# A fused attention and mixture layer: splits, early maxima and final projections are put in another order, and the early maxima rotate over three PSUM banks

**Profiler page.** How to read it: one execution, slowest core, us unless ns; L and a number is a source line. 1 busy time by engine, 2 the same in 40 slices (tenths; PEclk the granted TensorE clock), 3 DMA queues, 4 the chain that set the end, 5 groups by cost and what they waited for, 6 DMA issues and landing times.

```text
span 852.8 us, 24636 instructions
## 1 busy us (share of the span) xinstructions
PE 820.7 (96%) x8492; PEld 365.3 (43%) x8492; DVE 759.8 (89%) x1473; ACT 617.0 (72%) x808; POOL 319.1 (37%) x542
## 2 busy tenths in 40 slices
PE   5889999898999999999999999999999999999996
PEld 3455566244434434344444344444343443444454
DVE  6797776787999999999999999999999999999922
ACT  5675555234788788878888788787887888888873
POOL 1354444243333433334334333333333333343341
PEclk9899999899999999999999999999999999999999
DMA  5257222200111111111111111111111111111012
GB/s 175 69 144 202 74 75 75 74 1 1 41 42 42 41 43 42 49 53 51 46 40 40 40 40 40 40 40 40 40 40 49 54 48 45 40 40 40 2 39 62
DMA packets 42037, 46.02 MB, mean 54 GB/s; under 512 B 7516, under 2 KB 30812, under 8 KB 41992
## 3 DMA queue, kind: packets, MB, share of 16 engines
q1 hardware_dynamic: 41992, 45.43, 19.6%
HBM read 30.33 MB, written 14.68 MB: 53 GB/s over the span
## 4 chain that ended last, share of the span: by engine, by line
PE 89%; DVE 5%; issue 2%; ACT 2%; DMA 1%; POOL 0%; POOLq 0%; SPq 0%; DVEq 0%; ACTq 0%
PE psum L1325 33%; PE psum L450 21%; PE psum L1293 17%; PE psum L774 3%; PE psum L760 2%; PE psum L766 2%; PE psum L796 2%; PE psum L719 1%; PE psum L736 1%; PE psum L1361 1%; PE psum L1336 1%; DVE res L975 1%; PE psum L746 1%; PE psum L528 1%; ACT probs L1432 1%
## 5 line engine op out<-in xcount | busy, mean ns | idle before, releaser
L487 DVE TENSOR_REDUCE negmax<-psum 128x1 f32<-128x512 f32 x976 | 590.2, 681 | 10.1 <-PE psum L450 10.0
L1432 ACT ACTIVATE probs<-psum 128x1024 f32<-128x1024 f32 x512 | 497.5, 1022 | 128.6 <-PE psum L1293 128.6
L1256 POOL TENSOR_TENSOR probs<-probs,factor 128x256 f32<-128x256 f32 x256 | 187.1, 731 | 390.9 <-ACT probs L1432 390.8
L1325 PE MATMUL psum<-probs,v_stage 128*32 128x256 f32 x4096 | 325.2, 392 | 3.6 <-POOL v_stage L502 2.2
L450 PE MATMUL psum<-k_stage,q_stage 63*128 63x128 bf16 (+7 forms) x1792 | 248.5, 290 | 3.5 <-DVE negmax L472 2.6
L1293 PE MATMUL psum<-q_stage,k_stage 63*128 63x128 bf16 (+7 forms) x1792 | 218.0, 288 | 2.8 <-issue 1.4
L450 PEld LDWEIGHTS psum<-k_stage,q_stage 63*128 63x128 bf16 (+1 forms) x1792 | 111.3, 94 | 160.5 <-issue 88.1
L1325 PEld LDWEIGHTS psum<-probs,v_stage 128*32 128x32 f32 x4096 | 82.0, 108 | 120.1 <-issue 109.6
L1293 PEld LDWEIGHTS psum<-q_stage,k_stage 63*128 63x128 bf16 (+1 forms) x1792 | 81.0, 94 | 114.7 <-ACT probs L1432 87.7
L678 POOL TENSOR_TENSOR hid<-relu 128x512 f32<-128x512 f32 x32 | 41.2, 1302 | 79.1 <-ACT relu L916 78.7
L908 ACT ACTIVATE relu<-psum,bcol 128x512 f32<-128x512 f32 x32 | 22.0, 686 | 54.8 <-PE psum L766 54.7
(11 more groups left out here) (99 smaller groups left out, 468.4 us busy)
## 6 DMA issues: line engine op xcount, KB each, us to landing
k_stage<-k_parts SPq DMA_DIRECT2D x64, 192.0 KB
q_parts<-parts SPq DMA_DIRECT2D x48, 128.0 KB, 2.4
k_parts<-parts SPq DMA_DIRECT2D x48, 128.0 KB, 2.4
q_stage<-q_parts SPq DMA_DIRECT2D x64, 96.0 KB
factor<-in_factors SPq DMA_DIRECT2D x32, 128.0 KB, 2.6
k_stage<-in_k_rows SPq DMA_DIRECT2D x64, 48.0 KB
out<-acc SPq DMA_DIRECT2D x8, 256.0 KB, 2.3
q_stage<-in_const_rows SPq DMA_DIRECT2D x64, 6.0 KB
```

Source lines behind the costliest of these rows:

```text
L487: nc.vector.tensor_reduce(negmax[:, slot_of(v), j, a, h:h + 1], psum[:, bank, :], AX_X, ALU.max, negate=True).then_inc(half_used, 1)
L1256: nc.gpsimd.tensor_tensor(tile, tile, factor[:, slot], ALU.mult).then_inc(d_ready, 1)
L1325: ins = nc.tensor.matmul(y_ps[g:g + VP, cols], v_stage[:, slot, i, a, :], probs[:, (2 * i + c) % PROBS, a, cols], start=(i == 0 and begins ...
L1432: nc.scalar.activation(probs[:, n % PROBS], psum[:, bank:bank + 2, :], ACT.Exp).then_inc(e_ready, 1)
```

**Timings so far.**

- time, median of 3: 854.8 us
- profiled execution: its time / span: 854.56 us / 852.8 us
- TensorE matmul busy: 820.7 us (96%)
- VectorE busy: 759.8 us (89%)
- ScalarE busy: 617.0 us (72%)
- granted TensorE clock, 20 to 45 us / 45 to 68 us / 68 to 141 us: 0.86 / 0.93 / 1.00
- granted TensorE clock, 156 to 178 us / 178 to 198 us / 837 to 853 us: 0.84 / 1.00 / 0.88
- VectorE busy, 45 to 68 us: 21.62 us
- TensorE busy, 68 to 141 us / 215 to 806 us: 73.00 us / 588.28 us
- row sum of the last 16 tiles, on VectorE: 2.30 us

**Computes.**

```python
x  = L0_attn_x                                   # (4, 1024, 128) f32
xn = layernorm(x)
# attention: 16 heads of 8, every key seen by every query
scores = einsum('bhtd,bhsd->bhts', q, k) / sqrt(8) + slopes[:, None, None] * minimum(s - t, 0)
attn   = (softmax(scores) @ v) @ W_proj + b_proj          # q, k, v = split(xn @ W_qkv + b_qkv)
# experts: 8 low-rank variants of one feed-forward (128 -> 512 -> 128), the top two by gate
for e in range(8):
    gate  = (top_i == e).sum(-1) * top_v.sum(-1)
    inter = xn @ wi.T + bi + (xn @ lora_A[e].T) @ lora_B[e].T
    ffn  += gate * (relu(inter) @ wo.T + bo)
return x + attn + ffn
```

**Change tried.** The early halves rotate over banks 1, 2 and 5 instead of 2 and 5, and TensorE may be three ahead of the reductions instead of two. On VectorE the first gate sum comes before the row sum of the last tiles; the splits of chunks 1 to 6 come after the output addition of the step, and those of chunk 7 are spread over the early halves of chunk 6, one after every third. On ScalarE the high parts of chunk 1 move behind the copies of chunk 2's queries and keys. The last dense output addition goes between two reductions of the first unit. At the end, one turn and projection goes to the unit before the last, three pairs stay in the last unit, two steps or so apart, and chunks 4 and 5 go behind it, around the turning of the last group's output.

```diff
-HALF_BANKS = (2, 5)
+HALF_BANKS = (1, 2, 5)
     def first_half(pe, v, a, j, h):
-        wait(pe, half_used, n - 1)
-        max_half(pe, 0, v, a, j, h, HALF_BANKS[n % 2])
+        wait(pe, half_used, n - 2)
+        max_half(pe, 0, v, a, j, h, HALF_BANKS[n % RING])
...
+    MAXIMA_BANK = 3
+    LAST_SPLIT = {(CHUNKS - 2, 6 + 3 * n): (n // 3, n % 3) for n in range(6)}
...
         def maxima(c):
             if early(c):
+                if c == CHUNKS - 2:
+                    pe.wait_ge(vx_copied, CT * CHUNKS)
...
-                    pe.wait_ge(vx_copied, CT * CHUNKS)
-                    steps.turn_maxima(pe, 0, 0, VX_BANKS[2])
+                    steps.turn_maxima(pe, 0, 0, MAXIMA_BANK)
...
         if c == 0:
             pe.wait_ge(y_chain, CHUNKS - 1)
+            pe.wait_ge(steps.half_used, len(FIRST_HALVES) - 2)
... ScalarE
                     gate(c + 1)
-                    if c == 0:
-                        high_parts(1, 1)
...
                 copy_qk(c + 2, par)
+                if c == 0:
+                    high_parts(1, 1)
                 high_parts(c + 2, par)
... VectorE
         choose(1, 1)
+        gate_sum(0, 0)
         norms.row_sums(dve, 3)
         norms.means(dve, 3)
-        gate_sum(0, 0)
         split_qk(0, 0)
...
-                for _ in range(sum(EARLY_HALVES[c])):
+                for n in range(sum(EARLY_HALVES[c])):
                     half = next(halves)
                     steps.reduce_half(dve, *half)
+                    if (c, n) in LAST_SPLIT:
+                        split_step(CHUNKS - 1, (CHUNKS - 1) % 2, *LAST_SPLIT[c, n])
...
                 copy_products(c + 2, par)
-                if c == 0:
-                    split_qk(1, 1)
                 choose(c + 2, par)
-                split_qk(c + 2, par)
             if c + 1 < CHUNKS:
                 add_output(dve, c, par)
+            if c == 0:
+                split_qk(1, 1)
+            if c + 3 < CHUNKS:
+                split_qk(c + 2, par)
... attention
-    TURN_BANK = [4] * (EARLY + 1) + [0]
-    OUT_BANK = [5] * (EARLY + 1) + [1]
+    TURN_BANK = (4, 4, 4, 4, 2, 3, 4, 0)
+    OUT_BANK = (5, 5, 5, 5, 5, 1, 5, 1)
+    TURN_AFTER = (0, 1, 2, 3, 0, 0, 4, 0)
+    OUT_AFTER = (0, 1, 2, 3, 4, 0, 5, 6)
+    TURN_AT = {(UNITS - 2, 5): 0, (UNITS - 1, 0): 1, (UNITS - 1, 3): 2, (UNITS - 1, 6): 3}
+    PROJECT_AT = {(UNITS - 2, 7): 0, (UNITS - 1, 2): 1, (UNITS - 1, 5): 2, (UNITS - 1, 7): 3}
+    LAST_TURNS = range(len(TURN_AT), EARLY)
... TensorE, behind the last unit
+        for c in LAST_TURNS:
+            turn_heads(c)
         turn_y(LAST_GROUP, LAST_BANK)
+        for c in LAST_TURNS:
+            project(c)
         turn_heads(EARLY)
         turn_heads(EARLY + 1)
         project(EARLY)
... VectorE, first unit: add_last_output
+                if first(t, v) and i == LAG - 1 and n == SPREAD[i][0] + 2:
+                    dense.add_last_output(dve)
...
-                if i == LAG - 1 and first(t, v):
-                    dense.add_last_output(dve)
```

More of the change, by code:

```diff
@@ L471, in reduce_half @@
         dve.wait_ge(half_ready, n + 1)
-        nc.vector.tensor_reduce(negmax[:, v, j, a, h:h + 1], psum[:, HALF_BANKS[n % 2], :], AX_X, ALU.max,
+        nc.vector.tensor_reduce(negmax[:, v, j, a, h:h + 1], psum[:, HALF_BANKS[n % RING], :], AX_X, ALU.max,
                                 negate=True).then_inc(half_used, 1)
@@ L616, in dense_programs @@
     X_BANK = Y_BANK = 0
+    SECOND_X_BANK = 2
+    MAXIMA_BANK = 3
     LAST_Y_BANK = 7
@@ L640, in x_bank @@
     def x_bank(c):
-        return HALF_BANKS[0] if c == 1 else X_BANK
+        return SECOND_X_BANK if c == 1 else X_BANK
     def y_bank(c):
@@ L912, in body @@
                 if c == CHUNKS - 1 and f == 2:
-                    steps.copy_maxima(act, 0, 0, VX_BANKS[2])
+                    steps.copy_maxima(act, 0, 0, MAXIMA_BANK)
                 for k in range(2):
@@ L967, in copy_products, with split_step @@
                 nc.vector.tensor_copy(xa[:, par, n], bank[:, XA:XA + C]).then_inc(vx_copied, 1)
+        def split_step(c, par, j, k):
+            k0 = 6 * c + 3 * j
+            if k == 0:
+                dve.wait_ge(high, 2 * c + j + 1)
+                wait(dve, parts_out[par][j], 16 * NC * (c // 2))
+                nc.vector.tensor_tensor(res[:, j], proj[:, par, j], parts[:, par, j, 0], ALU.subtract).then_inc(split, 1)
+            elif k == 1:
+                dve.wait_ge(split, k0 + 1)
+                nc.vector.tensor_copy(parts[:, par, j, 1], res[:, j]).then_inc(split, 1)
+            else:
+                dve.wait_ge(split, k0 + 2)
+                nc.vector.tensor_tensor(parts[:, par, j, 2], res[:, j], parts[:, par, j, 1], ALU.subtract).then_inc(split, 1)
         def split_qk(c, par):
             for j in range(2):
[L972 to L979, removed]
+                for k in range(3):
+                    split_step(c, par, j, k)
         def wide(a):
@@ L1343, in turn_heads @@
             pe.wait_ge(y_done, 2 * ((PAIRS * (batch + 1) - 1) // RING + 1))
-            wait(pe, turn_copied, min(c, EARLY))
+            wait(pe, turn_copied, TURN_AFTER[c])
             if c == 0:
@@ L1358, in project @@
                 pe.wait_ge(turn_copied, c + 1)
-            wait(pe, out_added, min(c, EARLY))
+            wait(pe, out_added, OUT_AFTER[c])
             for n in range(CT):
@@ L1390, in body @@
                 ring_halves(t, v, i, 3)
[L1391 to L1395, removed]
+                if (v, i) in PROJECT_AT:
+                    project(PROJECT_AT[v, i])
+                if (v, i) in TURN_AT:
+                    turn_heads(TURN_AT[v, i])
         units(body, pe)
@@ L1440, in act_program @@
         act.wait_ge(turn_ready, EARLY + 1)
+        act.wait_ge(out_ready, EARLY - 1)
         nc.scalar.activation(turned[:, EARLY % 2], psum[:, TURN_BANK[EARLY]], ACT.Copy).then_inc(turn_copied, 1)
@@ L1481, in body @@
                     dve.wait_ge(y_done, 2 * (earlier(t, v) + 1))
[L1482 to L1486, removed]
+                if (v, i) in PROJECT_AT:
+                    add_projection(PROJECT_AT[v, i])
+                if (v, i) in TURN_AT:
+                    copy_turned(TURN_AT[v, i])
         units(body, dve)
+        for c in LAST_TURNS:
+            copy_turned(c)
         invert_sums(LAST_GROUP)
         norm_y(dve, nc.vector.tensor_tensor, LAST_GROUP, UNITS - LAST_GROUP * RING)
+        for c in LAST_TURNS:
+            add_projection(c)
         copy_turned(EARLY + 1)
```

**Predicted.** TensorE was taken to bound the kernel nearly everywhere, with gains only in its idle time at the edges and the slow clock after it: 3.0 + 0.5 + 4.8 + 1.0 + 3.2 = 12.5, so 842.3, stated as 843.0 us (837.0 to 851.0).

**Outcome.**

| | before | after |
|---|---|---|
| median | 852.64 us (4 runs, 849.10 to 856.56) | 841.38 us (4 runs, 840.92 to 841.93) |
| profiled execution: its time / span | 854.56 / 852.8 us | 840.92 / 839.1 us |
| TensorE / VectorE / ScalarE busy | 820.7 / 759.8 / 617.0 us | 810.2 / 768.1 / 616.0 us |

A forecast was written before the change was run, and what follows sets the result against it.

The forecast's parts named there:

- 3.0 us for the removed wait behind the gate sum: At the start: TensorE's 3.0 us wait behind a ReLU goes, since the gate sum now comes before the row sum.
- 0.5 for the output addition: At the start: the 1.9 us wait for the output addition goes, but only 0.5 us is counted as gain.
- I take all 3.0: At the start: the whole 3.0 us that TensorE stood behind a ReLU is counted as gain.
- the 1.9 us wait: At the start: TensorE's wait for the output addition, which it would meet again at the values as VectorE is busy.
- 4.8 us to moving the splits away: In chunk 6: without six splits ahead of the first early maxima, TensorE's idling and the slow clock go, 4.8 us in all.
- 2.9 of waits and 2.9 of clock less 1.0: In chunk 6: 2.9 us of waits and 2.9 of slow clock saved, 1.0 lost to splits among the maxima loading VectorE.
- Elsewhere a third bank gives nothing: TensorE is full there: Outside chunk 6: the third bank of the early halves gains 0, TensorE being already full.
- Into attention: At the first weighting's 2.2 us wait: the last output addition, moved two reductions ahead, gains 1.0 us.
- The end: In and behind the last unit: three pairs of projection and turn leave the unit, gaining 3.2 us net.
- a pair's price as 1.3 us: In the last unit: each pair of projection and turn taken out saves 1.3 us, three of them 3.9.
- The unit before takes on: In the unit before the last: the work it takes on costs 0.7 us, deducted from the end's 3.9.
- the two pairs placed there were to cost nothing: Behind the last unit: two pairs fill TensorE's waits for the last normalisation, at a cost of about nothing.

**Why the prediction was right in its total and wrong in three of its steps.**

Measured, 841.38 us against a forecast of 843.0 (837.0 to 851.0), 1.3% faster by the medians and 1.5% by the ratio on record. **The main cause:** two parts carry most of the gain. Spreading the last turns and projections is worth 5.0 us (with the old order at the end the kernel takes 846.39): a pair of them costs TensorE 1.6 us inside the last unit and fits into waits that TensorE has anyway behind it (0.92, 0.72 and 1.64 us before). The third bank of the early maxima is worth 4.5 (with two banks the kernel takes 845.90): the second score block of a pair no longer waits for a reduction, and a pair takes 0.39 us instead of 0.77. The earlier last addition is worth 2.7 by the medians (844.06) and 1.7 in the profiles, moving the splits of chunk 7 0.7 (842.11), which is within the spread, and the new order at the start costs 1.9 (with the old one 839.46). The single effects sum to 11.0. That 11.3 lie between the two medians is no proof of the sum: the third bank and the splits cover for each other, the runs of one kernel spread over 1 to 5 us, and the kernel before took 855.02 and 855.88 us when it was measured again, which makes 13.6 and 14.5.

**The clock of the kernel before** is in the difference too. Of ten of its executions eight had a mean granted clock of 0.986 and took 853.87 to 856.48 us, and two had 0.994 and took 850.67 and 850.84. The profiled one is of the first kind. Against the two others the changed kernel, at 0.995 to 0.996, gains 9.4 us, so an estimated 4 of the 13.7 us between the two profiles are slow clock that the kernel before pays in most executions and not in all. The forecast counted such a price once, in chunk 6.

**The start: wrong in sign.** The forecast took 3.0 us for the removed wait behind the gate sum and 0.5 for the output addition. Measured, TensorE is 3.2 us later at chunk 4 in the two profiles, and putting the start back gains 1.9. The failed step is "I take all 3.0". ScalarE's wait did shrink, from 3.9 to 1.8 us, but TensorE's did not go. The ReLU that had held it 2.96 us still held it 1.90, as ScalarE takes two squares ahead of that ReLU and stood 1.57 us for the row sum that they need; and VectorE's copy of chunk 2's values held it 1.58 more. TensorE still ended the value matmuls of chunk 2 some 2.5 us earlier: the granted clock from 20 to 45 us was 1.00 instead of 0.86, and 0.7 of the 2.5 it was ahead at 22 us already, as it was with the old start too.

Nor was that lead worth much. The stretch ends at a gate, a point where TensorE needs VectorE's copy of chunk 3's values, and VectorE is nearly full up to there: 21.62 us of 23 between 45 and 68 in the kernel before. TensorE's lead can only turn into waiting at that gate, whose wait grew from 0.49 to 3.72 us. The forecast saw this gate, and applied it to the 1.9 us wait alone, not to the 3.0 ahead of it.

And the gate itself moved 1.56 us later, by a chain that it had not seen. ScalarE, now early, stood 4.3 us until the store of chunk 0's key parts let go of its buffer; the gated bias queued behind it, GpSimd's addition behind that, and VectorE's first output addition stood 2.9 us. Taking the bias out from behind the store brought the kernel to 838.64 us and the gate forward by 2.86 us; with the old start the kernel takes 839.46, so this wait is about all that the new order costs. Last, idle time in one piece ahead of the gate was followed by slow matmuls behind it, on the critical path (5.36 us instead of 3.73). Before, the slow matmuls came after the 1.9 us wait, ahead of the gate, where TensorE had time to lose.

**Chunk 6: right size, wrong part.** The forecast gave 4.8 us to moving the splits away, 2.9 of waits and 2.9 of clock less 1.0; the stretch gained 5.4. (The waits in the trace of before are 2.42 and 0.21 us, and a pair of expert matmuls at full clock takes 1.13, not the forecast's 0.95, so both terms were a little high.) But with the splits back in one row and three banks, the kernel takes 842.11 us, 0.7 more, though the wait is there (2.10 us). Spread among the maxima they make VectorE late at several blocks, which costs nearly as much as the single wait. With the splits spread and two banks the stretch takes 2.86 us more. The 47.19 us of before also hold about 2.5 us of slow clock (two pairs of expert matmuls at 2.08 and one at 1.73 against 1.13), which neither kernel with only one of the two parts showed. Without them 44.7 are left, which is what the kernel with spread splits and two banks took (44.68). So by this estimate 2.5 of the 5.4 are that execution's clock and 2.9 the two parts together, and spreading the splits gives nothing without the third bank. In how many executions the clock falls here stays open.

**"Elsewhere a third bank gives nothing: TensorE is full there": wrong.** Chunk 7 gained 1.80 us, and lost them again with two banks (24.94 us, against 24.97 before). The profile of the kernel before counted TensorE as busy for all of the 18.50 us from 176 to 194.5, but the second block of a pair stood until a reduction freed its bank, and the two blocks took 0.77 us in turn instead of 0.39 side by side. The sign of it was in the trace of the kernel before: VectorE idle 0.48 us before every four reductions, while TensorE seemed full.

**Into attention: 1.0 forecast, 3.1 in the trace.** The wait for the last output addition fell from 2.24 to 0.60 us, 1.6, not 1.0; the rest, 1.4, is slow clock after it in the profiled execution of the kernel before, left out of the sum: with the addition put back late the wait was 2.23 us and the clock behind it stayed full.

**The end: mechanism right, size off, 3.2 forecast, 6.65 in the trace.** The forecast took a pair's price as 1.3 us, from a step of 3.17 and a floor of 1.9 set by ScalarE's two exponentials. In the chain of waits after the change a plain step lasts 1.55 us, a step with a projection 2.74, one with a turn 2.23: their mean, 2.17, is above ScalarE's 1.94 for two exponentials, so ScalarE can catch up in the long steps; it stood 0.30 us for TensorE before each run of them and is not in the chain from 802 to 829 us. A pair costs 1.6 us, and three of them 4.9. With a projection in the last step the 0.92 us wait of the last weighting for GpSimd is hidden too. The unit before takes on 0.33 us, not 0.7. Behind the last weighting the two pairs placed there were to cost nothing; that stretch got shorter by 1.4 us, as the last 16 projection matmuls took 2.05 instead of 3.68 us. With the old order they took 3.07, so part of this too is the clock of one execution. Putting the old end back gave 5.0 us by the medians.

The forecast had the start 6.7 us too short, and the four stretches behind it 0.6, 1.8, 2.1 and 3.5 us too long. These nearly cancel, so that the total came out is in good part luck, and it says little for the steps.

**What to carry to other kernels.**

Where two engines meet at a gate, ask which of them opens it: time won ahead of it on the other engine becomes waiting, and an engine that gets early may run into a store that it never used to meet. A busy engine in the profile is no proof that a ring of buffers is deep enough; look for the idle time of its partner and for pairs of instructions that take twice the time of one. A floor set by another engine holds for the mean of several steps, not for each step, as long as buffers let it catch up.

**What the runs showed of the hardware.**

Whether the clock of TensorE falls after a wait of some 2 us differs, also between executions of one kernel. Of ten executions of the kernel before, eight had a mean granted clock of 0.986 (853.87 to 856.48 us) and two 0.994 (850.67 and 850.84 us). Around a wait of 2.24 us it was 0.79 (204 to 210 us) in the kernel before, and around one of 2.23 us at the same place 1.00 (200 to 206 us) in the kernel with the old addition. In chunk 6 a wait of 2.42 us was followed by matmuls at half their speed, which is 1.2 instead of 2.4 GHz, and one of 2.10 us by none. Busy times of the three kernels (stretch, its length, busy times of TensorE, weight load, VectorE, ScalarE and GpSimd, then the granted clock), before, then changed, then with the splits ahead:

```profile
156.00:178.00 22.00, 21.69 (x92) 9.50 (x93) 15.00 (x27) 6.58 (x14) 9.59 (x8) 0.84 0.17 48
```

```profile
154.00:176.00 22.00, 21.11 (x104) 9.59 (x103) 20.90 (x34) 7.96 (x16) 10.57 (x8) 1.00 0.14 37
```

```profile
154.00:176.00 22.00, 19.37 (x93) 8.21 (x92) 19.64 (x34) 7.95 (x16) 9.60 (x8) 1.00 0.27 73
```

TensorE was least busy, 19.37 us of 22, in the last, and the clock stayed full. The Trainium skill, "TensorE: Matmul & The Clock Gate", section "Part 1: The HAM clock gate", says of the slow matmuls at the start of a kernel that their number varies from run to run; the ten executions agree in that they vary, though the slow stretches of the profiled one lie in its middle (0.84 from 156 to 178 us). Such a price should stand in a forecast as a chance, not as a sum. Over all its executions the kernel before, with its waits of 1.9 to 3.0 us at several places, spread over 849 to 857 us; the changed kernel, in four, over 840.9 to 841.9.
